# The last two key groups reused at the turn between two attention passes, weight readings respaced, and a feed forward reordered

**Profiler page.** The page is one execution under the profiler, slowest core; times in us unless marked ns, Lnnn a source line. Parts: engine busy times, 40 slices in busy tenths (PEclk is TensorE's granted clock), DMA queues, the critical chain, the costliest instruction groups (busy, mean ns, idle before and its releaser), DMA issues.

```text
span 2366.4 us, 39146 instructions; the slowest of 8 cores (2352.2 to 2366.4 us)
## 1 busy us (share of the span) xinstructions
PE 2275.5 (96%) x10468; PEld 1019.4 (43%) x10468; DVE 1613.8 (68%) x3582; ACT 1154.4 (49%) x2174; POOL 737.1 (31%) x726
## 2 busy tenths in 40 slices
PE   6999999999999999799999999999998899999997
PEld 3444444444444444344444444444443344444443
DVE  6567777777777766444457878788656677777774
ACT  5545655555555656355554344434443444444432
POOL 1434434334434344534344434444430000000000
PEclk9999999999999999899999999999999999999999
DMA  9769888889999979998998999999876633344332
GB/s 274 202 137 204 199 213 193 204 201 213 197 205 207 195 178 235 199 209 207 216 217 185 223 216 218 225 225 222 171 134 180 151 75 76 82 88 90 76 68 63
DMA packets 731927, 418.39 MB, mean 177 GB/s; under 512 B 651840, under 2 KB 651840, under 8 KB 727232
## 3 DMA queue, kind: packets, MB, share of 16 engines
q1 hardware_dynamic: 714048, 333.56, 65.9%
q0 software_dynamic: 15216, 71.85, 10.9%
q10 hardware_dynamic: 2448, 10.49, 1.1%
HBM read 201.86 MB, written 56.62 MB: 109 GB/s over the span
## 4 chain that ended last, share of the span: by engine, by line
PE 67%; DVE 13%; issue 6%; DMA 5%; ACT 5%; SPq 2%; POOL 1%; DVEq 0%; ACTq 0%; POOLq 0%
PE bank L570 33%; PE bank L555 29%; DMA pt<-pbuf 2%; PE bank L683 2%; DVE s L948 2%; DVE hh L1139 2%; ACT hq L1456 2%; PE bank L672 1%; SPq L1485 1%; PE bank L542 1%; DVE z L1102 1%; DVE osb L1151 1%; PE bank L503 1%; DMA zn_scr<-zn 1%; ACT z L1402 1%
## 5 line engine op out<-in xcount | busy, mean ns | idle before, releaser
L570 PE MATMUL bank<-vr,pt 128*128 128x512 f16 x4096 | 970.2, 380 | 13.7 <-DMA pt<-pbuf 13.4
L570 PEld LDWEIGHTS bank<-vr,pt 128*128 128x128 f16 x4096 | 400.7, 98 | 502.1 <-issue 23.9
L852 DVE SCALAR_TENSOR_TENSOR z<-z,al,bank 128x512 f32<-128x512 f32 x480 | 358.3, 747 | 277.8 <-PE bank L570 271.4
L555 PE MATMUL bank<-kb,qs 128*128 128x512 f16 x2048 | 529.4, 381 | 16.8 <-ACT bank L1344 16.4
L1290 ACT ACTIVATE pbuf<-bank,nb,kcol 128x512 f16<-128x512 f32 x256 | 199.0, 777 | 603.9 <-DVE nb L867 595.0
L402 POOL TENSOR_TENSOR tb<-kb 128x512 f16<-128x512 f16 x128 | 150.2, 1173 | 905.8 <-DMA kb<-vr 893.2
L555 PE MATMUL bank<-tb,qs 128*128 128x512 f16 x1536 | 396.7, 381 | 4.5 <-DVE mh L1032 4.5
L555 PEld LDWEIGHTS bank<-kb,qs 128*128 128x128 f16 x2048 | 201.0, 98 | 262.3 <-issue 24.4
L672 PE MATMUL bank<-w1a,xqt 128*128 128x512 fp8e4 x896 | 220.4, 387 | 21.2 <-DMA xqt<-xqb 10.0
L555 PEld LDWEIGHTS bank<-tb,qs 128*128 128x128 f16 x1536 | 148.9, 98 | 191.7 <-issue 18.6
L1290 ACT ACTIVATE pbuf<-sc,nb,kcol 128x512 f16<-128x512 f32 x256 | 205.4, 802 | 0.0
(11 more groups left out here) (149 smaller groups left out, 2310.6 us busy)
## 6 DMA issues: line engine op xcount, KB each, us to landing
xb<-x_in SPq DMA_DIRECT2D x124, 512.0 KB, 5.4
xn_scr<-vr SPq DMA_DIRECT2D x128, 256.0 KB, 6.1
vr<-xn_scr SPq DMA_DIRECT2D x128, 256.0 KB, 4.1
wstream<-w1t POOLq DMA_DIRECT2D x32, 1024.0 KB, 7.6
wstream<-w2t POOLq DMA_DIRECT2D x32, 1024.0 KB, 6.8
w_scr<-wo SPq DMA_DIRECT2D x32, 256.0 KB, 4.6
z<-x_in SPq DMA_DIRECT2D x16, 512.0 KB, 5.2
y_out<-osb ACTq DMA_DIRECT2D x16, 512.0 KB, 5.3
```

The lines of the kernel that those rows point to most:

```text
L555: mm = eng.matmul(out[:], qs[:, p, slot, i, :], src(i), start=(first and i == 0), stop=(i == 3), skip_group_check=True)
L570: mm = eng.matmul(ZB[b][:], pt[:, a, s % 2, kt, :], vt(kap, kt // 4)[:, half * 512:half * 512 + 512], start=(kt == 0), stop=(kt == 7))
L852: eng.scalar_tensor_tensor(out=dst, in0=dst, scalar=al[:, a, s % 2:s % 2 + 1], in1=ZB[b][:], op0=ALU.mult, op1=ALU.add).then_inc(d_z, 1)
```

**Old kernel.**

- time, median of 3 runs: 2370.39 us (2366.05 to 2389.11)
- profiled execution: 2367.93 us; span of its slowest core, core 4, 2366.4 us
- spans of the 8 cores: 2352.2 to 2366.4 us, granted clock 0.989 to 0.992
- TensorE busy: 2275.5 us (96%), 10468 matmuls
- VectorE, ScalarE, GpSimd busy: 1613.8 us (68%), 1154.4 us (49%), 737.1 us (31%)
- DMA: 418.39 MB, mean 177 GB/s; queue of the transposes and plain copies 65.9% of 16 engines' span, GpSimd's queue 10.9%
- chain that ended last: PE 67%, DVE 13%, issue 6%, DMA 5%, ACT 5%

**Reference program.**

```python
x = x + layernorm(attention(layernorm(x)))            # one head, 16384 tokens of 1024
#   q = xn Wq^T + bq, k = xn Wk^T + bk, v = xn Wv^T + bv, softmax(q k^T / 32) v
x = x + layernorm(bitlinear(gelu(bitlinear(x, W1, b1)), W2, b2))   # 1024 -> 4096 -> 1024

def bitlinear(x, W, b):
    w_scale = clip(mean(abs(W)), 1e-5)
    Wq = clip(round(W / w_scale), -1, 1) * w_scale            # three values
    x_scale = clip(max(abs(x), axis=-1), 1e-5)
    xq = clip(round(x * 127 / x_scale), -128, 127) * x_scale / 127
    return xq @ Wq.T + b
```

**Patch.** Three parts. Pass two takes key groups 14 and 15 first, which pass one has just left in `kb`, `tb` and `vr`, and then groups 0 to 13 (`key_group`, `ahead`, `last_slot`); so 8 token blocks (each of 2 x 128 tokens) are neither stored to `xn_scr`, loaded back, transposed again, nor summed again by GpSimd. The readings of W1 and W2 are respaced: the first reads two chunks of 1 MB in each of slots 60 to 67 and ten in sixteen slots behind, to slot 77, instead of four in five slots over 60 to 84; the second spreads its 32 chunks over slots 81 to 117 instead of 87 to 118. And the helper that took a projection of the feed forward through its statistics, its addition to x and the next statistics in one go is split in three parts (`sums_of_projection`, `added`, `sums_of_x2`, with `shift` apart), which VectorE's program places between other work, with an order written out for tiles 0 and 1; ScalarE's program is laid out to match. The first transposed tile of the feed forward is also issued ahead of a store and two loads.

```diff
 
 NS = 128
-NK = 128
+NK = 120
 NKX = 64
+NST = 56
 VR = 10
...
-WSC = 85
-QNT0 = 87
+WSC = 79
+QNT0 = 81
 
 
 def sum_slot(n):
 
-    return SUM0 + 4 * n // 5
+    return SUM0 + n // 2 if n < 16 else SUM0 + 8 + (n - 16) * 10 // 16
 
 
 def sums_of(s):
 
     return [n for n in range(32) if sum_slot(n) == s]
+
+
+QUANT = {QNT0 + i * 38 // 32: i for i in range(32)}
+
+
+def key_group(g):
+
+    return g if g < 16 else g - 2
+
+
+def ahead(s, d):
+
+    k = s + d
+    if k < NKX:
+        return k
+    return k - 8 if 72 <= k < NK + 8 else -1
 
 
...
+def last_slot(kg):
+
+    return 4 * (kg if kg < 14 else kg + 2) + 3
+
+
 def pv_done(kap):
 
-    return 4 * (4 * (kap // 4) + 3) + 4
+    return 4 * last_slot(kap // 4) + 4
 
...
         def vt(kap, b):
-            return vr[:, (kap % VR) * 2 + b, :]
+            return vr[:, ((kap + 8) % VR) * 2 + b, :]
 
...
-                    if s + 4 < NK:
-                        sums(s + 4)
+                    if ahead(s, 4) >= 0:
+                        sums(ahead(s, 4))
...
-                    if QNT0 <= s < QNT0 + 30:
-                        eng.wait_ge(d_wo, s - QNT0 + 1)
-                        stream(s - QNT0 + 34)
+                    if s in QUANT and QUANT[s] < 30:
+                        eng.wait_ge(d_wo, QUANT[s] + 1)
+                        stream(QUANT[s] + 34)
...
-                        kap = 4 * g + kt % 4
+                        kap = 4 * key_group(g) + kt % 4
...
-                            eng.wait_ge(s_k[4 * (g % 2) + i], 32 * (g // 2 + 1))
+                            eng.wait_ge(s_k[4 * (g % 2) + i], 32 * (kg // 2 + 1))
...
-                        eng.wait_ge(g_t, 16 * g + 13)
+                        eng.wait_ge(g_t, 16 * kg + 13)
...
-                    if s >= 125:
+                    if 125 <= s < 127:
                         exponents(s - 125, 1)
                     if 62 <= s < 66:
                         inverse(s - 62, 0)
-                    if s >= 126:
-                        inverse(s - 126, 1)
-                        normal(s - 126)
+                    if s == 126:
+                        inverse(0, 1)
+                        normal(0)
...
-                def summed(t):
+                def sums_of_x2(t):
 
                     eng.wait_ge(d_x2, t + 1)
-                    k = moments(lambda half: x2(t)[:, half * 512:half * 512 + 512])
-                    shift(k, d_n2)
-
-                def projected(t):
+                    return moments(lambda half: x2(t)[:, half * 512:half * 512 + 512])
+
+                def sums_of_projection(t):
 
                     eng.wait_ge(p_j, t)
-                    k = moments(lambda half: bank[7 if half == 0 else 0][:])
-                    shift(k, d_n1)
+                    return moments(lambda half: bank[7 if half == 0 else 0][:])
+
+                def added(t, k):
+
                     eng.wait_ge(a_xr, t)
...
-                    summed(t)
...
+                def hidden_scale(t):
+
+                    eng.wait_ge(dve, c.n)
+                    eng.tensor_tensor(out=hh[:, t % 2, 0:1], in0=hh[:, t % 2, 4:5],
+                                      in1=hh[:, t % 2, 5:6],
+                                      op=ALU.max).then_inc(dve, c.up())
+                    scales(hh[:, t % 2, :], d_hk, wsc[:, 1:2])
+
+                def hidden(t, q):
+
+                    eng.wait_ge(a_hq, 4 * t + q + 1)
+                    part = hq[:, q * E:(q + 1) * E]
+                    eng.tensor_single_scalar(out=part, in_=part, scalar=-MAGIC,
+                                             op=ALU.add).then_inc(d_hq, 1)
+
+                k = sums_of_x2(0)
                 zadd(NS - 2, 2)
                 zadd(NS - 2, 3)
-                summed(0)
+                shift(k, d_n2)
+                exponents(2, 1)
+                inverse(1, 1)
+                scaled(0)
+                normal(1)
+                rounded(0)
+                zadd(NS - 1, 0)
+                zadd(NS - 1, 1)
                 exponents(3, 1)
                 inverse(2, 1)
+
+                k = sums_of_projection(1)
                 normal(2)
-                scaled(0)
-                zadd(NS - 1, 0)
-                zadd(NS - 1, 1)
-                rounded(0)
-                projected(1)
+                shift(k, d_n1)
+                after_up(0, 0)
+                added(1, k)
+                k = sums_of_x2(1)
+                after_up(0, 1)
+                shift(k, d_n2)
                 zadd(NS - 1, 2)
                 zadd(NS - 1, 3)
...
+                after_up(0, 2)
+                inverse(3, 1)
+                normal(3)
+                scaled(1)
+                after_up(0, 3)
+                rounded(1)
+                after_up(0, 4)
+                after_up(0, 5)
+                biggest(0, 0)
+                after_up(0, 6)
+                after_up(0, 7)
+                biggest(0, 1)
+                hidden_scale(0)
+                after_up(1, 0)
+                hidden(0, 0)
+                hidden(0, 1)
+                after_up(1, 1)
+                hidden(0, 2)
+                hidden(0, 3)
+                after_up(1, 2)
+
+                k = sums_of_projection(2)
+                after_up(1, 3)
+                shift(k, d_n1)
+                after_up(1, 4)
+                added(2, k)
+                k = sums_of_x2(2)
+                after_up(1, 5)
+                shift(k, d_n2)
+                biggest(1, 0)
+                after_up(1, 6)
+                scaled(2)
+                after_up(1, 7)
+                rounded(2)
+                biggest(1, 1)
+                hidden_scale(1)
+
+                k = sums_of_projection(3)
+                hidden(1, 0)
+                shift(k, d_n1)
+                hidden(1, 1)
+                hidden(1, 2)
+                hidden(1, 3)
+                added(3, k)
+                kx = sums_of_x2(3)
+                for t in range(2, NT):
+                    after_up(t, 0)
+                    if t + 1 < NT:
+                        shift(kx, d_n2)
+                    after_up(t, 1)
+                    if t + 1 < NT:
                         scaled(t + 1)
...
-                    if t >= 2:
-                        k = down_sum(t - 2)
-                    if t < NT:
...
-                        for q in range(4):
-                            eng.wait_ge(a_hq, 4 * t + q + 1)
-                            part = hq[:, q * E:(q + 1) * E]
-                            eng.tensor_single_scalar(out=part, in_=part, scalar=-MAGIC,
-                                                     op=ALU.add).then_inc(d_hq, 1)
-                        if t + 2 < NT:
-                            projected(t + 2)
+                    k = down_sum(t - 2)
+                    after_up(t, 4)
+                    after_up(t, 5)
+                    shift(k, d_n3)
+                    biggest(t, 0)
+                    after_up(t, 6)
+                    after_up(t, 7)
+                    down_out(t - 2, k)
+                    biggest(t, 1)
+                    hidden_scale(t)
+                    if t + 2 < NT:
+                        k = sums_of_projection(t + 2)
+                    hidden(t, 0)
+                    if t + 2 < NT:
+                        shift(k, d_n1)
+                    hidden(t, 1)
+                    hidden(t, 2)
+                    hidden(t, 3)
+                    if t + 2 < NT:
+                        added(t + 2, k)
+                        kx = sums_of_x2(t + 2)
+                k = down_sum(NT - 2)
+                shift(k, d_n3)
+                down_out(NT - 2, k)
                 k = down_sum(NT - 1)
                 shift(k, d_n3)
                 down_out(NT - 1, k)
...
-                factors(2, 1)
...
-                def projected(t):
+                def less_mean(t):
 
                     eng.wait_ge(s_xr[t % 4], 16 * (t // 4 + 1))
                     eng.wait_ge(d_n1, t)
                     eng.activation(out=x2(t), in_=x2(t), func=AF.Identity,
...
                     eng.wait_ge(p_pv, pv_done(kap - VR))
-                    if kap - VR < NKX:
+                    if kap - VR < NST:
...
 
-                    kap = s + 4
-                    if 8 <= kap < NK and kap % 4 == 0:
-                        g = kap // 4
+                    kap = ahead(s, 4)
+                    if 8 <= kap and kap % 4 == 0:
                         if kap >= NKX:
                             eng.wait_ge(s_v[kap % 2], 32 * ((kap - NKX) // 2 + 1))
-                        if kap % 4 == 0:
-                            eng.wait_ge(p_m4, 4 * (g - 1))
+                        eng.wait_ge(p_m4, last_slot(kap // 4 - 2) + 1)
                         turn(kap)
-                    kap = s + 5
-                    if NKX <= kap < NK:
-                        load_v(kap)
-                    if QNT0 < s <= QNT0 + 32:
-                        i = s - QNT0 - 1
+                    if ahead(s, 5) >= NKX:
+                        load_v(ahead(s, 5))
```

(103 more changed lines are left out.)

**Effect.** Run time went up by 23.4%.

The changed kernel is slower by about 23 per cent: 2985.48 us, median of 4 runs (2923.64 to 3116.67), beside 2369.09 us for the kernel before; the ratio is 1.2345, 95% interval 1.2221 to 1.247. The profiled execution took 2923.64 us.

What follows compares the result with a forecast made beforehand. The prediction took TensorE to bound the kernel, busy 2275.5 of 2366.4 us, so only its idle stretches could pay. Gains of 11 + 8 + 7 = 26 us took 2370 to 2344 us, range 2320 to 2367.

Steps and rivals of the forecast that it cites:

- three terms: Gains forecast at the turn between the passes, the way into the feed forward and the steady feed forward: 11 + 8 + 7 = 26 us.
- the turn: Between pass one and pass two, 940 to 980 us: about 28 us lost in all, of which 11 us would be gained.
- the way into the feed forward: From 1830 to 1870 us, near 20 us lost with the window ahead; earlier rounding and transposing of tiles 0 and 1 returns 8 us.
- way to the other side: Slots 63 to 66: GpSimd's division waits for a store, holding back a chunk; TensorE stalls 40 us in all, kernel 2384 us.
- The steady feed forward: Feed forward's repeating tiles, about 32.3 us each: with the projection's statistics spread, VectorE's chain stops setting the pace, gaining 7 us.

**Why the prediction was wrong.**

The prediction was 2344 us (2320 to 2367), a gain of 26 us in three terms, and gave 0.06 to a loss of over 1 per cent. The kernel lost 23 per cent.

**The main cause.** SyncE's program in a slot used one variable for all it issues. The kernel before set it to the block four slots ahead, issued the first transpose of a key group, set it to the block five slots ahead, and issued the value load, the token load, the store and the other transposes. The change replaced the second assignment by an argument to the value load, and the rest fell back to four slots ahead. With that one assignment put back, the kernel took 0.9926 of the time before (0.9878 to 0.9974) instead of 1.2345; with it alone taken from the kernel before, that took 1.2439 (1.2233 to 1.2644). Both directions agree, and nothing else of the change is needed for the loss.

**The step that failed.** It was the first one: that the change acts in three stretches only, the turn, the way into the feed forward and the feed forward. Pass one was put at nothing, without a reason given, and the issue order in SyncE's loop isn't mentioned at all, though the diff changes it. Yet 449.5 of the 555.7 us between the two spans arose before the end of pass one (first division at 1388.5 instead of 939.0 us), and 128.3 us in pass two.

**Why one slot costs so much.** The lead of the token loads was exactly one slot. Before, the tokens issued in slot s were read by VectorE in slot s + 1, and a flight of 5 to 6 us was hidden in a slot of 13 us. With the lead gone they are issued and read in the same slot, behind the transpose of the exponentials of the slot before. Exponentials, transpose issue, key transposes, token load (5.91 us in the chain), statistics, maxima, next exponentials then form a ring through SyncE, VectorE and ScalarE, and the slot's length is the ring's: 21.3 us on average (700 us over 1973/60 slots), 24.4 us in one that the chain was followed through. Of the 8.3 us more per slot, 5.7 are TensorE idle (186.3 us in those 32.9 slots) and 2.7 are slower matmuls: 513.73 us busy for 1973 matmuls is 0.260 us each against 0.216 in the kernel before, at a granted clock of 0.85 against 1.00. At the clock of 1.00 the spacing of 0.216 us agrees with the 215.7 ns that the Trainium skill, "TensorE: Matmul & The Clock Gate", section "Wait — 56ns, not 53.3ns?", gives for 512 columns at 2.4 GHz.

**Two chains, not one.** With only the token loads and stores late the first division came at 1372.8 us; with only the trailing key transposes late at 1224.3 us; with both at 1388.5 us. The second chain ran through GpSimd, where a reciprocal root of 0.7 us stood behind sums that waited for the late transpose. With the root placed ahead of the sums, and the transposes still late, the first division came at 1012.3 instead of 1224.3 us; the 80 us that remain above 932.0 go with TensorE's own waits for late key blocks, 50.4 us in pass one. In pass two, where no tokens are normalised, only the late transposes matter: 983.6 us with them late, 868.6 us with them in time; in the changed kernel TensorE waited there 84.6 us for key blocks, in 14 places. Token loads and stores were moved together; the store alone wasn't tried, but VectorE's wait for the tokens grew from 11.2 us before to 219.2 us in the changed kernel, and to 433.6 us with the loads and stores late alone.

**The three terms, read from the kernel with the assignment put back.**
- The turn between the passes, forecast as 11 us gained: mis-sized, it gave nothing. From 900 to 1260 us TensorE was busy 334.62 us beside 334.80 before, and the first matmul with Wv came later, at 1801.3 us beside 1793.2 (medians of the eight cores 1792.2 and 1787.4). TensorE waited 17.8 us for ScalarE, which stood before late weight chunks. The prediction had named such a way to the other side: GpSimd's division waits for a store and holds back a chunk. That happened at a small scale, in 6.4 of the 17.8 us; behind the other 11.4 the chunk stood behind GpSimd's sums of key blocks. With the weights spaced as before and the reused groups kept, that wait vanished, TensorE was busy 352.49 us in the same window, and the first matmul with Wv came at 1779.1 us (median 1772.2). So the reused groups do free 15 to 18 us, and the denser reading takes them.
- The way into the feed forward, forecast as 8 us: 38.0 us became 33.2 us, so 5, from the first matmul with Wv to the first of `up`.
- The steady feed forward, forecast as 7 us: 535.2 us became 521.1 us on the slowest core, so 14; by the medians of the eight cores, 533.7 and 525.2, it is 8, close to the forecast. VectorE's chain no longer sets the pace: TensorE's waits for VectorE's hidden tiles (7.9 and 2.7 us before, in the two buffers) came to 4.4 us in all, and with the weights also spaced as before TensorE was busy 440.00 of 440.00 us from 1860 to 2300 us.

The way to the other side that the prediction priced at 2384 us, chunks held back behind the division, thus had the mechanism of about 6 us of waiting and did not reach the cause of the 555.7 us.

**What to carry to other kernels.**

In a diff of a kernel whose engines each run a program in order, follow every variable that a deleted line set to its last use, and write down for each transfer the slot in which it is issued and the slot in which it is read, before and after. A lead of one slot is a resource: taken away, the transfer's flight and all that its queue issues before it enter the slot's length, in stretches that the change was never meant to touch. A small instruction that other engines need goes ahead of long ones that may wait: one root of 0.7 us behind four sums cost 212 us over pass one.

**What the runs showed of the hardware that was not expected.**

- A kernel whose TensorE was busy 96 per cent of the span had hardly any slack in its issue order: one slot (13 us) of delay in SyncE's issues cost 8.3 us in each slot of pass one, while the DMA engines' share fell from 0.89 to 0.55. A low DMA share beside waits for DMA meant late issues, not slow transfers: a token load took 5.5 us to land, 5.4 before.
- From 200 to 900 us, in pass one, about a third of the loss (2.7 of 8.3 us a slot) was slower matmuls: the granted clock was 0.85 with TensorE idle for a quarter of the time, against 1.00 with it idle for 0.5 us in all.
